# A ViT block with sparse experts on one core: a third row buffer, weight copies spread over two units, and two products of the front moved

## The chip, the cores and the metric

One core of a Trainium2 chip runs the whole program. The metric is the device time of one execution in microseconds.

## The reference

128 images of 64x64 pixels are cut into 16 patches each and embedded in 192 columns; with one class token an image has 17 rows, so there are 2,176 rows. A linear attention (elu+1 features, 12 heads of 16 columns, within each image) and a feed-forward layer of sparse experts follow, each behind a layer norm and added to its input:

```
h = concat(cls_tok, patches @ W.T + b + pos)                  # 128 x 17 x 192
q, k = elu(q) + 1, elu(k) + 1                                  # of layernorm(h) @ w_qkv.T
kv = einsum('bhsd,bhse->bhde', k, v); z = 1 / einsum('bhsd,bhd->bhs', q, k.sum(-2))
h = h + einsum('bhde,bhsd,bhs->bhse', kv, q, z) @ w_proj.T + b_proj
x = layernorm(h)                                               # the FFN input, X2 in the kernel
logits_fk = (x @ W_fk + b_fk) @ emb_fk_n.T                     # 128 neurons; logits_rk alike
w_fk = top4(softmax(logits_fk)), divided by its sum + 1e-8     # w_rk alike
y = sum_n w_fk[n] * (x @ f_know[n])                            # f_know[n]: 192 x 128
out = h + sum_n w_rk[n] * (y @ r_know[n])                      # r_know[n]: 128 x 192
```

Only the four chosen neurons of a row contribute, so each row is multiplied with 4 of 128 matrices in the feature half and 4 of 128 in the restore half.

## The kernel before

**The front.** The rows are cut into 19 tiles of 7 images (119 rows; the last has 34). `step(i, j)` is written once per engine and runs for i = 0 to 23; it is a pipeline of six stages, so that in step i tile i is embedded, tile i-1 gets its queries, keys and values, tile i-2 its attention, tile i-3 its projection, tile i-4 its FFN input and logits, and tile i-5 its four best neurons. The order of the work on each engine is the order of the code in `step`; semaphores alone (`need`) tie the engines together. On TensorE the order in a step is: turn of Y (L418), embedding (L425), S, the keys with the queries (L433), denominators (L441), projection (L448), queries and keys (L455), values V (L459), turn of the FFN input X2 (L465), the inverses spread over columns, RD (L472), the middle product of the FFN's logits (L480), attention output O (L489), logits (L494). ScalarE empties X2T at L639, RD at L643 and the middle product at L647; VectorE adds the embedding's bias at L805, which frees the PSUM bank that the turn of X2 shares, and inverts the denominators at L851.

**Slots.** The tiles are two segments: 0 to 8 and 9 to 18. Within a segment every (row, chosen neuron) pair gets a slot in a list sorted by neuron; the slots of a neuron start at a block of 32 rows. Each neuron has one fixed block; what overflows goes to spare blocks, whose neuron is only known at run time (`ETAB`). Lists are cut into chunks of 512 rows: 8 fixed and 9 spare chunks, in the order fixed, spare, fixed, spare, ..., and one spare chunk at the end (`ORDER`). A chunk is two units, so a stage has 34.

**GpSimd** moves rows between tiles and lists with indirect DMAs, four for each tile (one per chosen neuron): scatter of X2 into the lists (L1091), gather of the feature results (L1097), scatter of their weighted sum h, gather of the restore results. Its own order of these is fixed: for each segment it waits until the feature stage is stored, then gathers tile t and scatters h of tile t-2 in turn. The gather of tile t waits until VectorE has combined tile t-3 (three buffers in `G`).

**Stages.** There are four: feature 0, feature 1, restore 0, restore 1 (stage and segment). In each, SyncE loads the rows of a chunk into `XB` (2 buffers, L376, one DMA) and stores the results of a chunk from `YB` (2 buffers, L381); `load(c + 2)` stands ahead of `store(c)`, waits until the rows of chunk c have been turned, and is therefore issued behind `store(c - 1)`, which waits for that chunk's last evacuation. TensorE turns a unit's rows (L560), ScalarE copies them to `XBT` (L690), TensorE multiplies four blocks of 32 rows with their neurons' weights, twice per unit (L578), and ScalarE copies the product to `YB` (L698). In ScalarE's order `turned(u + 1)` stands ahead of `product(u)`.

**Spare weights.** A spare block's weights lie somewhere in `W`, at an address read from `ETAB`. TensorE takes them from a copy: a set is the weights of four blocks (half a unit), 36 sets a stage, and `spare_weights` copies sets in pairs (L333) into the buffers `WS`, which are cut out of what is left of `ROOM`, `G` and `X2`: five in a feature stage, ten in a restore stage. A set waits until TensorE has used the set that held its buffer. Every fourth pair of feature stage 0, every third of feature stage 1, every second of restore stage 0 and every third of restore stage 1 is copied by ScalarE (`by_act`), two pairs ahead and both sets at once, behind `product(u)`; the others by VectorE. VectorE copies all of feature stage 0's ahead of its first combine (`beside`), those of feature stage 1 in five parts behind the combines of tiles 0 to 4, those of restore stage 0 in six parts behind the combines of tiles 13 to 18 (`late` = 13, where it first waits for the restore weights), and those of restore stage 1 in nine parts ahead of `finish` of tiles 0 to 8. A combine of tile t (L999 to L1005) waits for its four gathers. `finish` (L1022) adds the restore results to H.

**Weights.** The feature weights lie in the lower and upper half of `W`; the restore weights (12 MB, L395) are loaded by SyncE over them once feature stage 1's last product is done.

Of the kernel before, what the change touches and what calls it, by code (L numbers as in the profile page):

```python
# [36 lines left out]
AHEAD = 2  # L37
MAXB = -(-max(TOKS) // BS)
# [40 lines left out]
def vit_block(nc, xt_d, wt_d, bias_d, wqkv_d, wproj_d, bproj_d, wmid_d, bmid_d, emb_d, f_d, r_d, const_d, out_d):  # L79
# [4 lines left out]
    with ctx:  # L84
# [28 lines left out]
        XB = ROOM[:, 0:2 * 4 * D].rearrange("p (j c) -> p j c", j=2)  # L113
# [35 lines left out]
        def front(parts, shape, dt=f32):  # L149
# [84 lines left out]
            rows_in0 rows_in1 rows_T rows_T_evac mm_done mm_evac stored0 stored1 w_ready_dve w_ready_act w_used  # L234
# [5 lines left out]
        class Stage:  # L240

            def __init__(self, n, src, dst):
# [5 lines left out]
                at = 2 * 4 * D  # L248
# [70 lines left out]
        def spare_weights(eng, copy, kind, signal, st, first, count):  # L319
            at = 4 * first  # L320
            _, e = nc.values_load_multi_w_load_instructions(ETAB[0:1, st.rest + 2 * st.seg, at:at + 4 * count], engines=[kind],  # L321
                                                            min_val=0, max_val=(NN - 1) * st.wcol,
                                                            skip_runtime_bounds_check_because="ETAB is clamped to the last neuron")
            for k in range(first, first + count):
                before = k - len(st.WS)
                if before < 0:
                    need(eng, "mm_done", st.unit0)
                elif before % 2 == 0:
                    eng.wait_ge(S["w_used"], (st.set0 + before) // 2 + 1)
                else:  # L330
                    eng.wait_ge(S["mm_done"], st.unit0 + [u for u in range(UNITS) if st.spare_set(u, 1) == before][0] + 1)
                for b in range(4):
                    last = copy(st.WS[k % len(st.WS)][:, b * st.wcol:(b + 1) * st.wcol], W[0:st.m, ds(e[4 * (k - first) + b], st.wcol)])  # L333
                last.then_inc(S[signal], 1)
# [7 lines left out]
        def _(sp):  # L342
# [29 lines left out]
            def experts(st):  # L372
                def load(c):
                    g = st.chunk0 + c
                    need(sp, "rows_T", 2 * (g - 1))
                    sp.dma_start(XB[:, g % 2, 0:4 * st.width].rearrange("p (g d) -> p g d", g=4), chunk(st.src, ORDER[c])).then_inc(S[f"rows_in{g % 2}"], 16)  # L376
# [31 lines left out]
        def _(pe):  # L408
# [3 lines left out]
            def step(i, j):  # L412
# [14 lines left out]
                if on(i, 2):  # L427
                    need(pe, "qmask_ready", b + 1)
                    need(pe, "yT_evac", a + 1 if on(i, 1) else b + 1)
                    for r in range(3):  # L430
# [3 lines left out]
                        last.then_inc(S["s_done"], 1)  # L434
                    need(pe, "qks_ready", b + 1)
# [39 lines left out]
                if on(i, 4):  # L475
                    need(pe, "x2T_evac", d + 1)
                    need(pe, "log_evac", d)
                    need(pe, "o_rec", capped(b + 1))
                    for cc in range(2):
                        last = mm(PE_MID, WMID[:, cc], X2T[:, jd, cc], start=(cc == 0), stop=(cc == 1))  # L480
                    last.then_inc(S["mid_done"], 1)
# [69 lines left out]
            def experts(st):  # L551
                def turn(u):
                    g = st.unit0 + u
                    c = g // 2
                    if u % 2 == 0:
                        pe.wait_ge(S[f"rows_in{c % 2}"], 16 * (c // 2) + 16)
                    need(pe, "rows_T_evac", g - 1)
                    for t in range(2 * st.na):
                        at = (u % 2 * 2 * st.na + t) * st.m
                        last = tr(PB[g % 2][0:st.m, t * 128:(t + 1) * 128], XB[:, c % 2, at:at + st.m], ID)  # L560
# [610 lines left out]
```

## Time and profile before

| | us |
|---|---|
| median of 3 runs | 706.8 |
| lowest, highest | 702.19, 716.58 |
| the profiled execution's own time | 710.79 |
| its span, first to last instruction | 708.9 |

Busy time over the span: TensorE 457.5 us (65%), VectorE 358.0 (51%), ScalarE 263.0 (37%), GpSimd 410.1 (58%); mean granted clock of TensorE 0.787. The shares are means over stretches that have little in common: the front until about 228 us, slots and the first scatter until 292, feature stage 0 from 295.9 to 364.2, feature stage 1 from 378 to 446.6, the load of the restore weights from 447.4 to 483.5, restore stage 0 until 569, restore stage 1 from 577 to 645, the last gathers from 648 to the end. The stretches are read one by one in the views below: busy time per stretch, the engines' timelines with what ended each idle time, and the waits of TensorE added up within a stage. PE is TensorE, PEld its weight loads, ACT ScalarE, DVE VectorE, POOL GpSimd. A bracket behind an instruction gives the engine's idle time ahead of it and what released it; "issue" means nothing that the profile shows.

### The profile page before, as it was taken

How to read it: one execution, taken by the hardware profiler on the slowest of the kernel's cores; microseconds unless marked ns; L12 is line 12 of the kernel's file. 1: busy time of each engine (PE TensorE's matmuls, PEld its weight loads, DVE VectorE, ACT ScalarE, POOL GpSimd, SP SyncE). 2: the span in 40 equal slices, each digit the busy share in tenths (PEclk: the TensorE clock that was granted, in tenths of full speed). 3: DMA queues.
4: the chain of work that ended last, by engine and by line, in shares of the span. 5: the costliest groups of instructions: out<-in, count | busy, mean ns of one | idle time of the engine just before them, and what ended most of it. 6: DMA issues, size and time to landing. Idle time of an engine off the chain costs nothing.

```text
span 708.9 us, 16750 instructions
## 1 busy us (share of the span) xinstructions
PE 457.5 (65%) x5651; PEld 332.2 (47%) x5651; DVE 358.0 (51%) x1327; ACT 263.0 (37%) x767; POOL 410.1 (58%) x631
## 2 busy tenths in 40 slices
PE   3899999999995754388867898002177736772000
PEld 3788888888773432266645566001033313331000
DVE  4568888888845599834316335002323426630322
ACT  1334454445433000156645566102067716652000
POOL 2245555545623277777227775776777777713774
PEclk8899999999966555599998789655589969986555
DMA  7222222220097982467546655896166637764331
GB/s 216 87 87 88 71 59 86 86 86 21 24 417 317 207 232 73 134 217 243 185 140 176 196 179 184 322 417 216 46 207 222 230 116 231 254 193 139 86 90 39
DMA packets 42560, 117.25 MB, mean 165 GB/s; under 512 B 9070, under 2 KB 13836, under 8 KB 40252
## 3 DMA queue, kind: packets, MB, share of 16 engines
q1 hardware_dynamic: 28380, 80.69, 36.0%
q0 software_dynamic: 12544, 22.33, 10.6%
q10 hardware_dynamic: 1568, 13.37, 4.5%
q8 instruction: 37, 0.61, 0.4%
q14 instruction: 31, 0.25, 0.1%
HBM read 68.69 MB, written 49.29 MB: 166 GB/s over the span
## 4 chain that ended last, share of the span: by engine, by line
PE 20%; issue 15%; POOL 11%; DMA 10%; ACT 6%; DVE 3%; ACTq 1%; POOLq 1%; SPq 0%; DVEq 0%
PE PB L578 13%; POOL xs L1091 6%; DMA ROOM<-xs 5%; PE PB L560 5%; POOL G L1097 5%; DMA G<-ys,IDX 2%; ACT W L333 2%; ACT ROOM L698 1%; ACT XBT L690 1%; ACT ROOM L333 1%; ACT X L333 1%; ACTq L321 1%; DMA G<-zs,IDX 0%; DMA xs<-X,IDX 0%; ACT G L333 0%
## 5 line engine op out<-in xcount | busy, mean ns | idle before, releaser
L560 PE MATMUL PB<-CST,ROOM 128*96 128x128 f32 (+1 forms) x408 | 82.7, 320 | 91.4 <-DMA ROOM<-xs 51.7
L578 PE MATMUL PB<-W,XBT 128*32 128x192 f32 (+1 forms) x2112 | 109.3, 342 | 47.5 <-ACT XBT L690 26.3
L560 PEld LDWEIGHTS PB<-CST,ROOM 128*96 128x96 f32 (+1 forms) x408 | 45.7, 145 | 133.6 <-issue 80.3
L1097 POOL DMA_INDIRECT G<-zs,IDX x76 | 77.8, 1023 | 47.5 <-issue 47.1
L1097 POOL DMA_INDIRECT G<-ys,IDX x76 | 77.8, 1024 | 47.4 <-DMA ys<-ROOM 24.5
L578 PEld LDWEIGHTS PB<-W,XBT 128*32 128x32 f32 (+1 forms) x2112 | 60.2, 120 | 79.0 <-issue 36.6
L1091 POOL DMA_INDIRECT xs<-X,IDX x76 | 76.1, 1001 | 35.8 <-issue 34.3
L1091 POOL DMA_INDIRECT xs<-HSTG,IDX x76 | 76.2, 1002 | 31.3 <-issue 24.4
L698 ACT COPY ROOM<-PB 128x256 f32<-128x256 f32 (+1 forms) x136 | 57.7, 425 | 96.1 <-PE PB L578 96.1
L690 ACT COPY XBT<-PB 96x512 f32<-96x512 f32 (+1 forms) x136 | 64.8, 476 | 41.8 <-PE PB L560 39.2
L1022 DVE SCALAR_TENSOR_TENSOR H<-G,WQ,H 119x192 f32<-119x192 f32 (+1 forms) x76 | 31.8, 418 | 75.0 <-DMA G<-zs,IDX 73.0
L999 DVE TENSOR_SCALAR HSTG<-G,WQ 119x128 f32<-119x128 f32 (+1 forms) x19 | 5.7, 301 | 98.5 <-DMA G<-ys,IDX 98.5
L425 PE MATMUL PB<-W 128*119 128x192 f32 x228 | 45.2, 353 | 7.1 <-DMA W<-xt 7.1
L333 ACT COPY W<-W 128x192 f32 x120 | 31.9, 347 | 41.7 <-DMA W<-rknow 36.5
L1044 POOL TENSOR_TENSOR W<-W 119x1 f32<-119x1 f32 x38 | 8.5, 223 | 65.8 <-DVE W L827 54.2
L425 PEld LDWEIGHTS PB<-W 128*119 128x119 f32 x228 | 41.2, 202 | 7.0 <-DMA W<-bias 7.0
L333 DVE COPY W<-W 128x192 f32 x168 | 34.0, 274 | 17.6 <-PE PB L578 11.6
L626 ACT ACTIVATE W<-PB 96x476 f32<-96x476 f32 x19 | 10.7, 566 | 77.7 <-PE PB L455 77.7
L831 DVE TENSOR_TENSOR W<-PB,CST 119x476 f32<-119x476 f32 x57 | 36.6, 643 | 1.2 <-PE PB L433 1.2
L455 PE MATMUL PB<-W 96*96 96x119 f32 x304 | 36.7, 276 | 0.0
L333 DVE COPY X<-W 96x256 f32 x80 | 19.8, 308 | 32.4 <-PE PB L578 31.6
L455 PEld LDWEIGHTS PB<-W 96*96 96x96 f32 x304 | 35.9, 173 | 0.2
(167 smaller groups left out, 880.6 us busy)
## 6 DMA issues: line engine op xcount, KB each, us to landing
xs<-G ACTq DMA_DIRECT2D x2, 6528.0 KB, 26.3
ROOM<-xs SPq DMA_DIRECT2D x34, 384.0 KB
zs<-ROOM SPq DMA_DIRECT2D x34, 384.0 KB
W<-rknow SPq DMA_DIRECT2D x4, 3072.0 KB, 22.5
ys<-ROOM SPq DMA_DIRECT2D x34, 256.0 KB
ROOM<-xs SPq DMA_DIRECT2D x34, 256.0 KB
W<-xt SPq DMA_DIRECT2D x19, 357.0 KB, 3.3
W<-fknow SPq DMA_DIRECT2D x16, 384.0 KB, 3.9
```

The lines of the kernel that those rows point to most:

```text
L333: last = copy(st.WS[k % len(st.WS)][:, b * st.wcol:(b + 1) * st.wcol], W[0:st.m, ds(e[4 * (k - first) + b], st.wcol)])
L425: last = mm(PE_E, XT[:, j, k], WT[:, k], start=(k == 0), stop=(k == KC - 1))
L455: last = mm(PE_QK[:, m], WQKV[:, cc, m * HC:(m + 1) * HC], YT[:, ja, cc], start=(cc == 0), stop=(cc == 1))
L560: last = tr(PB[g % 2][0:st.m, t * 128:(t + 1) * 128], XB[:, c % 2, at:at + st.m], ID)
L578: last = mm(PB[2 + n % 4][b * BS:(b + 1) * BS, g * st.n:(g + 1) * st.n], XBT[0:st.m, n % 2, col:col + BS], w[:, at:at + st.n], start=(cc = ...
L626: A(EX, PE_QK, ACT.Exp)
L690: nc.scalar.copy(XBT[0:st.m, n % 2, 0:width], PB[n % 2][0:st.m, 0:width]).then_inc(S["rows_T_evac"], 1)
L698: nc.scalar.copy(st.YB[:, g % 2, u % 2 * 2 * st.n:(u % 2 + 1) * 2 * st.n], PB[2 + n % 4][:, 0:2 * st.n]).then_inc(S["mm_evac"], 1)
L831: V.tensor_tensor(SM[:, r].rearrange("p c e t -> p (c e) t"), PE_S[r].rearrange("p c e t -> p (c e) t"), IMASK.rearrange("p (o t) -> p o t ...
L1022: last = V.scalar_tensor_tensor(H[0:n, t], G[0:n, j, k], WQ[0:n, t, 1, k:k + 1], H[0:n, t], ALU.mult, ALU.add)
L1091: pool.indirect_dma_start(out=dst, out_offset=bass.IndirectOffsetOnAxis(ap=IDX[0:n, t, q, k:k + 1], axis=0), in_=src[0:n], in_offset=None, ...
L1097: pool.indirect_dma_start(out=G[0:n, t % 3, k, 0:cols], out_offset=None, in_=src, in_offset=bass.IndirectOffsetOnAxis(ap=IDX[0:n, t, q, k: ...
```

## The change

Four things change together; the numbers computed stay the same.

1. `XB` gets a third buffer (`NX = 3`) with a semaphore of its own; `load(c + 3)` stands ahead of `store(c)`. `YB` and the weight buffers begin 768 columns later in `ROOM`, which leaves one place there in place of two: the feature stages have four weight buffers instead of five, the restore stages still ten.
2. ScalarE copies one set behind a unit and the second set of the pair behind the next unit. The addresses of both are read ahead of the first.
3. In the front, the turn of X2 and its evacuation come behind S and ahead of the denominators (on ScalarE ahead of the exponentials); the middle product comes behind V, ahead of RD, and its evacuation ahead of RD's.
4. `late` is the first tile of segment 1, so VectorE copies restore stage 0's spare weights in ten parts behind the combines of tiles 9 to 18, and waits for the restore weights behind the combine of tile 9.

```
-        XB = ROOM[:, 0:2 * 4 * D].rearrange("p (j c) -> p j c", j=2)
+        XB = ROOM[:, 0:NX * 4 * D].rearrange("p (j c) -> p j c", j=NX)
-                at = 2 * 4 * D
+                at = NX * 4 * D
...
+        def spare_starts(kind, st, k):
+            return nc.values_load_multi_w_load_instructions(ETAB[0:1, st.rest + 2 * st.seg, 4 * k:4 * k + 8], engines=[kind], ...)[1]
...
                 def load(c):
                     g = st.chunk0 + c
-                    need(sp, "rows_T", 2 * (g - 1))
+                    need(sp, "rows_T", 2 * (g - NX + 1))
...
-                load(0)
-                load(1)
+                for c in range(NX):
+                    load(c)
                 for c in range(CHUNKS):
-                    if c + 2 < CHUNKS:
-                        load(c + 2)
+                    if c + NX < CHUNKS:
+                        load(c + NX)
                     store(c)
...
                         last.then_inc(S["s_done"], 1)
+                if on(i, 4):
+                    need(pe, "x2_ready", d + 1)
+                    need(pe, "emb_evac", capped(i + 1))
+                    for cc in range(2):
+                        last = tr(PE_X2T[:, cc], X2P[:, jd, cc * HC:(cc + 1) * HC], ID[0:P, 0:P])
+                    last.then_inc(S["x2T_done"], 1)
+                if on(i, 2):
                     need(pe, "qks_ready", b + 1)
...
                     last.then_inc(S["v_done"], 1)
                 if on(i, 4):
-                    need(pe, "x2_ready", d + 1)
-                    need(pe, "emb_evac", capped(i + 1))
-                    for cc in range(2):
-                        last = tr(PE_X2T[:, cc], X2P[:, jd, cc * HC:(cc + 1) * HC], ID[0:P, 0:P])
-                    last.then_inc(S["x2T_done"], 1)
+                    need(pe, "x2T_evac", d + 1)
+                    need(pe, "log_evac", d)
+                    need(pe, "o_rec", capped(b + 1))
+                    for cc in range(2):
+                        last = mm(PE_MID, WMID[:, cc], X2T[:, jd, cc], start=(cc == 0), stop=(cc == 1))
+                    last.then_inc(S["mid_done"], 1)
                 if on(i, 2):
                     need(pe, "o_rec", b + 1)
...
-                def weights(p):
-                    if 2 * p < SETS and st.by_act(2 * p):
-                        spare_weights(act, nc.scalar.copy, mybir.EngineType.Activation, "w_ready_act", st, 2 * p, 2)
+                def weights(p, half):
+                    if p < SETS // 2 and st.by_act(2 * p):
+                        if half == 0:
+                            starts[p] = spare_starts(mybir.EngineType.Activation, st, 2 * p)
+                        spare_weights(act, nc.scalar.copy, "w_ready_act", st, 2 * p + half, starts[p][4 * half:4 * half + 4])
...
                     product(u)
-                    if st.spare_set(u, 0) is not None:
-                        weights(st.spare_set(u, 0) // 2 + AHEAD)
+                    weights(pair(u - 1) + AHEAD, 1)
+                    weights(pair(u) + AHEAD, 0)
...
-            early, late = CUTS[1] - 4, CUTS[1] + 4
+            early, late = CUTS[1] - 4, CUTS[1]
```

## Rows read from the trace of the kernel before

**Rows 1.** Stretches: us, busy of PE, PEld, DVE, ACT, POOL, then clock, DMA, GB/s.
```profile
109.20:158.60 49.40, 49.28 (x490) 42.44 (x489) 40.49 (x151) 22.84 (x75) 26.38 (x85) 1.00 0.25 76
295.90:364.20 68.30, 59.53 (x1224) 44.64 (x1224) 27.03 (x112) 41.10 (x100) 36.16 (x36) 0.91 0.64 199
378.00:446.60 68.60, 58.20 (x1144) 42.65 (x1144) 31.13 (x120) 42.77 (x109) 48.55 (x48) 0.88 0.59 178
447.40:483.50 36.10, 0.00 (x0) 0.00 (x0) 1.34 (x4) 0.00 (x0) 27.76 (x28) 0.50 0.99 402
485.50:569.00 83.50, 49.34 (x612) 23.49 (x612) 26.93 (x109) 42.66 (x133) 63.49 (x64) 0.76 0.52 168
577.00:645.00 68.00, 47.96 (x612) 23.57 (x612) 30.48 (x116) 38.88 (x116) 36.05 (x35) 0.85 0.65 208
648.10:708.90 60.80, 0.00 (x0) 0.00 (x0) 16.73 (x40) 0.00 (x0) 40.66 (x40) 0.50 0.30 80
```

**Rows 2.** Timeline, one front step: start, us, engine, line, operation, [idle before <-releaser].
```profile
105.85 0.36 DVE L805 TENSOR_TENSOR H<-PB,W 119x192 f32 x1 [0.37 <-PE PB L425]
...
109.12 0.51 DVE L851 RECIPROCAL W<-PB 64x60 f32<-64x60 f32 x1
...
110.30 0.75 PEld L472 LDWEIGHTS PB<-W,CST 64*96 64x96 f32 x8 [0.17 <-issue]
...
110.78 0.38 ACT L639 COPY W<-PB 96x238 f32<-96x238 f32 x1
...
111.22 0.52 PEld L480 LDWEIGHTS PB<-W 96*128 96x128 f32 x4 [0.17 <-ACT W L639]
```

**Rows 3.** Timeline of GpSimd, 364 to 650.
```profile
367.39 1.06 POOL L1097 DMA_INDIRECT G<-ys,IDX  x1 [24.52 <-DMA ys<-ROOM]
...
429.08 1.02 POOL L1091 DMA_INDIRECT xs<-HSTG,IDX  x1 [3.46 <-DVE HSTG L1005]
...
442.26 1.07 POOL L1091 DMA_INDIRECT xs<-HSTG,IDX  x1 [2.87 <-DVE HSTG L1005]
...
468.23 1.04 POOL L1097 DMA_INDIRECT G<-ys,IDX  x1 [0.30 <-issue]
...
486.31 1.02 POOL L1091 DMA_INDIRECT xs<-HSTG,IDX  x1 [2.71 <-issue]
...
648.18 1.00 POOL L1097 DMA_INDIRECT G<-zs,IDX  x1 [24.59 <-issue]
```

**Rows 4.** TensorE's waits, feature stage 0: total us, times, longest us.
```profile
PE PB L560 <- DMA ROOM<-xs: 19.4, 5, 17.4
PE PB L578 <- ACT XBT L690: 6.5, 4, 1.8
```

**Rows 5.** TensorE's waits, feature stage 1.
```profile
PE PB L578 <- ACT XBT L690: 7.1, 5, 2.2
...
PE PB L560 <- DMA ROOM<-xs: 3.2, 5, 1.7
```

**Rows 6.** TensorE's waits, restore stage 1.
```profile
PE PB L560 <- DMA ROOM<-xs: 18.1, 7, 11.1
PE PB L578 <- ACT XBT L690: 8.6, 5, 2.4
```

**Rows 7.** Timeline around one pair of ScalarE's weight copies, feature stage 0.
```profile
338.33 2.55 ACT L333 COPY G<-W 96x256 f32 x8 [0.42 <-issue]
...
340.79 0.57 ACT L690 COPY XBT<-PB 96x512 f32<-96x512 f32 x1
...
341.42 1.68 PE L578 MATMUL PB<-W,XBT 96*32 96x128 f32 x32 [1.79 <-ACT XBT L690]
```

**Rows 8.** Timeline of VectorE and TensorE: last feature copy, combine 9, restore stage 0.
```profile
439.21 0.89 DVE L333 COPY X<-W 96x256 f32 x4 [4.78 <-PE PB L578]
...
483.76 0.28 DVE L999 TENSOR_SCALAR HSTG<-G,WQ 119x128 f32<-119x128 f32 x1 [21.79 <-DMA G<-ys,IDX]
...
511.55 1.70 PE L578 MATMUL PB<-W,XBT 128*32 128x192 f32 x16 [20.69 <-DVE W L333]
```

More of the change, by code:

```diff
@@ L317, in seg, with spare_weights @@
             return sum(t >= c for c in CUTS[1:])
-        def spare_weights(eng, copy, kind, signal, st, first, count):
-            at = 4 * first
-            _, e = nc.values_load_multi_w_load_instructions(ETAB[0:1, st.rest + 2 * st.seg, at:at + 4 * count], engines=[kind],
+        def spare_starts(kind, st, k):
+            return nc.values_load_multi_w_load_instructions(ETAB[0:1, st.rest + 2 * st.seg, 4 * k:4 * k + 8], engines=[kind],
                                                             min_val=0, max_val=(NN - 1) * st.wcol,
[L323 to L334, printed above, removed]
+                                                            skip_runtime_bounds_check_because="ETAB is clamped to the last neuron")[1]
+        def spare_weights(eng, copy, signal, st, k, starts):
+            before = k - len(st.WS)
+            if before < 0:
+                need(eng, "mm_done", st.unit0)
+            elif before % 2 == 0:
+                eng.wait_ge(S["w_used"], (st.set0 + before) // 2 + 1)
+            else:
+                eng.wait_ge(S["mm_done"], st.unit0 + [u for u in range(UNITS) if st.spare_set(u, 1) == before][0] + 1)
+            for b in range(4):
+                last = copy(st.WS[k % len(st.WS)][:, b * st.wcol:(b + 1) * st.wcol], W[0:st.m, ds(starts[b], st.wcol)])
+            last.then_inc(S[signal], 1)
         def pair_sem(i, j):
@@ L622, in step @@
                     softmax(e, je)
+                if on(i, 4):
+                    need(act, "x2T_done", d + 1)
+                    need(act, "mid_done", d - 1)
+                    nc.scalar.copy(X2T[:, jd], PE_X2T).then_inc(S["x2T_evac"], 1)
                 if on(i, 1):
@@ L636, in step @@
                 if on(i, 4):
-                    need(act, "x2T_done", d + 1)
-                    need(act, "mid_done", d - 1)
-                    nc.scalar.copy(X2T[:, jd], PE_X2T).then_inc(S["x2T_evac"], 1)
+                    need(act, "mid_done", d + 1)
+                    need(act, "log_done", d - 1)
+                    A(MID[:, jd], PE_MID, ACT.Identity, bias=BMID[:, 0:1]).then_inc(S["mid_evac"], 1)
                 if on(i, 2):
@@ L698, in product, with pair @@
                     nc.scalar.copy(st.YB[:, g % 2, u % 2 * 2 * st.n:(u % 2 + 1) * 2 * st.n], PB[2 + n % 4][:, 0:2 * st.n]).then_inc(S["mm_evac"], 1)
-                def weights(p):
-                    if 2 * p < SETS and st.by_act(2 * p):
-                        spare_weights(act, nc.scalar.copy, mybir.EngineType.Activation, "w_ready_act", st, 2 * p, 2)
+                starts = {}
+                def weights(p, half):
[3 more added lines that the diff above has]
+                        spare_weights(act, nc.scalar.copy, "w_ready_act", st, 2 * p + half, starts[p][4 * half:4 * half + 4])
+                def pair(u):
+                    return SETS if u < 0 or st.spare_set(u, 0) is None else st.spare_set(u, 0) // 2
                 for p in range(AHEAD):
-                    weights(p)
+                    weights(p, 0)
+                    weights(p, 1)
                 turned(0)
@@ L978, in beside @@
                     if not st.by_act(k):
-                        spare_weights(dve, V.tensor_copy, mybir.EngineType.DVE, "w_ready_dve", st, k, 2)
+                        starts = spare_starts(mybir.EngineType.DVE, st, k)
+                        spare_weights(dve, V.tensor_copy, "w_ready_dve", st, k, starts[0:4])
+                        spare_weights(dve, V.tensor_copy, "w_ready_dve", st, k + 1, starts[4:8])
             dve.wait_ge(S["etab_ready"], 1)
```

19 lines of the change are left out of this document (5 added, 14 removed).

## The prediction

> **What bounds the kernel now.** I read the stretches first, then GpSimd's timeline, then TensorE's waits inside the stretches. In the front, TensorE is busy 49.28 of 49.40 us at clock 1.00 [rows 1], so a wait can only be taken from it if it is one of its own small gaps. The expert stages look alike at first sight: TensorE is busy 59.53 of 68.30 us in feature stage 0, 58.20 of 68.60 in feature stage 1, 49.34 of 83.50 in restore stage 0 and 47.96 of 68.00 in restore stage 1 [rows 1]. But they don't weigh the same, and GpSimd's queue tells why [rows 3]. It starts gathering at 367.39, when feature stage 0 has been stored, and then issues bunches of four indirect transfers, a gather and a scatter for each tile, without rest until the last scatter lands and restore stage 1 can start at 577.0. In between it idles three times beyond the usual 0.30 us: 3.46, 2.87 and 2.71 us. From 367.39 to 468.23 there are 18 bunches, so (100.84 - 5.7)/18 = 5.3 us each. After 577 the end is set by restore stage 1: GpSimd sits 24.59 us idle until its output is stored (648.18), and 40 gathers follow to 708.9, in which TensorE does nothing [rows 1, 3].
>
> So the path is: front, feature stage 0, GpSimd's queue, restore stage 1, last gathers. Feature stage 1 matters only through VectorE: it copies that stage's spare weights between its combines, and the two stalls of 3.46 and 2.87 us are waits for a combine [rows 3]; the last of these copies had itself waited 4.78 us for TensorE to free a buffer [rows 8]. Restore stage 0 isn't on the path, although TensorE idles 20.69 us in it [rows 8]: its last spare weights follow the combine of tile 18, close to 562, whatever the beginning does, and it ends at 569, while GpSimd scatters until about 575.5.
>
> **Front.** The turn of X2 goes from behind V to behind S, the middle product from behind the inverses to ahead of them; each ScalarE evacuation moves with it. Nothing is added. ScalarE's copy of X2T starts at 110.78, after the exponentials, and TensorE's middle product starts behind it with 0.17 us of idle [rows 2]; placed earlier, the copy is long done. Per step at most 0.17 us, half of the time hidden behind L472: I take 0.07 x 15 full steps = 1 us. What is now early must have its inputs: the turn needs VectorE's L805, which ends 0.36 us after 105.85 while TensorE is still in S, and the middle product needs L851, done at 109.63, 0.67 us before L472 began [rows 2]. Bounds: 15 x 0.17 = 2.5 gained; if the turn, now ahead of the keys' product, delays the exponentials by its length (estimated at 0.3 us, what lies between L851's end and L472's start less V's tail) and that reaches the next Y through VectorE, 15 x 0.3 = 4.5 lost. **A = -1.**
>
> **Third row buffer.** Until now chunk c+2's rows are asked for when chunk c-1 is evacuated; with three, chunk c+3's. A unit costs TensorE 59.53/34 = 1.75 us in feature stage 0 and 47.96/34 = 1.41 in restore stage 1 [rows 1]. The load gains a whole chunk (two units: 3.5 and 2.8 us) and the bytes stay the same; SyncE's queue issues the same 17 loads and 17 stores a stage, and a load is still behind no store that it wasn't behind. TensorE's waits for rows are 19.4 us in feature stage 0, of which 17.4 is the start, so 2.0 [rows 4]; 3.2 in feature stage 1 [rows 5]; 18.1 - 11.1 = 7.0 in restore stage 1 [rows 6]. The longest single wait of feature stage 1 (1.7 us) is shorter than the 3.5 us gained, and restore stage 1's six average 1.2 us against 2.8, so I take all.
>
> **Spread copies.** ScalarE copied two sets at once: in the one shown, 2.55 us of copies, then the turned rows' evacuation 0.57, and TensorE waited 1.79 [rows 7]. Halved, the first evacuation comes 1.27 us sooner, so about 0.5 us of wait is left; in the next unit 0.37 + 1.3 + 0.57 us of ScalarE with its gaps, some 2.3 us, stand against a unit of 1.75 us, which leaves 0.6. Together 1.1 in place of 1.79; I take 0.5 saved a pair of sets. There are 4 such pairs in feature stage 0, 6 in feature stage 1, 6 in restore stage 1. Bounds: nothing (the same work on ScalarE), or all waits for it, 6.5, 7.1 and 8.6 us [rows 4 to 6].
> Feature stage 0, on the path: 2.0 + 4 x 0.5. **B = -4** (0 to -8.5).
>
> **Four weight buffers for five** (room goes to the third row buffer). A spare chunk takes exactly four sets, so set k now waits for set k-4, half a unit (0.5 us) later than k-5, or past a fixed chunk. With alternating chunks two fixed units (3.5 us) lie between a buffer's release and its next use, and a copy takes about 1 us (0.89 in [rows 8]), so TensorE isn't held. It does delay VectorE's last copies before combines 4 and 5 by 0.5 us. Against that, TensorE reaches these units earlier: rows 2.3 and 2.7 us (the waits up to there), ScalarE 4 and 5 x 0.5. Net 3.8 and 4.7 us. GpSimd's stalls are 3.46 and 2.87, less 0.30 each: 3.2 + 2.6 = 5.7 to be had; the first goes, and of the sum 4.7 is reached. **C = -4.7** (-5.7 to 0; worse below).
>
> **Restore copies moved from combine 13 to combine 9.** VectorE now waits for the restore weights behind combine 9, and combines 10 to 18 are queued behind that. Before, the weights take 36.1 us from 447.4 [rows 1], and combine 9's rows also land only at 483.76 because the transfers share the engines [rows 8]; so the wait costs nothing by itself. GpSimd wants combine 10 only after gathers 9 to 11, scatter 9 and gather 12, 20 issues or 26 us after 468.23: 494, against 483.5 + 1.5 (combine 9) + 2.2 (a pair copied) + 1.5 = 489. The cover is 5 us, and grows by the relative shift: the weights' load starts 4.0 + 3.2 + 3.0 = 10.2 us earlier, GpSimd's gather 9 only 4.0 + 4.7 = 8.7. Gone, the cover would turn each further us into one at the end. Restore stage 0 starts earlier, but its end stays tied to combine 18: priced at nothing, as the 6 us of cover to GpSimd's last scatter show.
> The stall of 2.71 at 486.31 is a wait for combine 9, thus for the weights' load: it shrinks with 10.2 - 8.7 = 1.5. **D = -1.5** (0 to -2.4).
>
> **Restore stage 1, on the path:** rows 7.0 + ScalarE 6 x 0.5 = 10. What is late next: the copies that VectorE makes between `finish` steps, paced by GpSimd's gathers (8 x 5.2 us after 577), and the store that must land before an output buffer is used again, since there are still two. I give 2 back. **E = -8** (0 to -16). Its end moves the gathers at 648.18 one for one; they stay 60.8 us.
>
> **Sum.** -1 - 4 - 4.7 - 1.5 - 8 = -19.2. The profiled execution took 710.8 us (span 708.9 and 1.9 around it), so it becomes 691.6. It is slower than the median shown (706.8) but inside 702.2 to 716.6; the mean of the four is 709.1, and less 19.2 that is 690. I predict **690 us**. About 2% is what a measurement of this kernel tells from no change; against 706.8 that is 692.7, so this forecast lies just past it.
>
> **Rivals.**
> 1. *The rows land no sooner.* The engines are 0.64 and 0.65 busy in feature stage 0 and restore stage 1, with scatters or gathers beside [rows 1]; a load asked earlier would then compete with the store and share its delay. Against it: during the weights' load the same engines reach 402 GB/s, in restore stage 1 208 [rows 1]. Left are A, the ScalarE halves (2, and 2 of C, 3 in E less 1): 709.1 - 7 = 702. The Trainium skill ("DMA: Bandwidth & Descriptors", Issuing engines are not separate DMA queues) says that transfers of all issuing engines run on the same 16 engines and interleave; by that rule a deeper prefetch buys issue time, not bandwidth, which is this rival; the longest landing that the trace shows, during the weights' load, agrees that they share.
> 2. *The clock rises too.* TensorE is at clock 0.85 in restore stage 1 and 0.91 in feature stage 0, against 1.00 in the front without gaps [rows 1]. If waits gone bring restore stage 1 to 0.95, its 47.96 busy us become 43: 5 us more, and 1 to 2 in the feature stage: 684. The Trainium skill ("TensorE: Matmul & The Clock Gate", HAM oscillation) says that idle gaps between bursts make the clock fall back, and that the cold start is paid again each time; the stage clocks above agree in direction.
> 3. *Slower: VectorE becomes the bound through the lost weight buffer.* Place: its copies in both feature stages. Its last one waited 4.78 us for TensorE [rows 8], so it has no lead to lose. If each of the 28 + 24 sets then holds TensorE by the 0.5 us that its buffer is freed later, feature stage 0 gets 14 us longer, and 12 us go to GpSimd's stalls; A and E stay, B to D vanish: 709.1 + 26 - 9 = 726. It decides where copy plus release exceeds the two fixed units of 3.5 us; a copy of about 1 us speaks against it.
>
> **Chances.** Forecast 0.50, rival 1 0.22, rival 2 0.17, rival 3 0.08, something else 0.03. The forecast's own range by its bounds is 682 to 700, with some 0.7 of it below 692.7. Faster by over 2%: 0.35 + 0.17 + 0.03 = 0.55; slower by over 2%: 0.09; within 2%: 0.36. The range of 8 in 10 takes in rival 1 and most of rival 2: 680 to 704.
>
> **What would show it.** A: the front's step shorter than 9.9 us, no idle ahead of L480. Row buffers: TensorE's waits for ROOM<-xs inside the stages near nothing. Spread: ScalarE's copies in fours, waits of 0.5 to 0.7 us twice in place of one of 1.8. C, D: GpSimd without the three stalls between the first gather and the last scatter. E: 648.18 - 577.0 = 71.2 us becomes about 63. Restore stage 0 starts without its 20.69 us wait and still ends with combine 18. It is wrong if TensorE waits for VectorE's copies in the feature stages, if a combine after 9 is late for its scatter, or if the store's landing holds ScalarE in restore stage 1.

## The result, and the profile after

The changed kernel takes 682.58 us (median of 4, 681.85 to 683.76), the kernel before 706.55 (median of 4). The medians are 24 us apart. The ratio is 0.968, 95% interval 0.964 to 0.973: faster. Ratios in this document leave out executions that took over 1.5% longer than the shortest of their kernel, here the one of 716.58 us of the kernel before. I had predicted 690, between 680 and 704. The profiled execution took 683.76 us, its span is 681.8, 27.1 less than before.

Cut at the events that the prediction used, the two traces compare like this. The ends of the stretches are: SyncE's first load of feature rows, GpSimd's first gather, SyncE's first load of restore stage 1, GpSimd's first gather from it, the end.

| stretch | before | after | difference | predicted |
|---|---|---|---|---|
| front, slots, first scatter | 292.5 | 287.2 | -5.2 | A: -1 |
| feature stage 0 | 74.9 | 65.9 | -9.0 | B: -4 |
| GpSimd's queue | 209.6 | 203.2 | -6.4 | C + D: -6.2 |
| restore stage 1 | 71.2 | 64.7 | -6.4 | E: -8 |
| last gathers | 60.7 | 60.7 | 0 | 0 |

The middle one is read from GpSimd's timeline of the changed kernel (columns as in [rows 2]); all other idle times between the first gather and 621.09 are the usual 0.30 us:

```profile
353.17 1.06 POOL L1109 DMA_INDIRECT G<-ys,IDX  x1 [14.78 <-DMA ys<-ROOM]
...
444.38 0.97 POOL L1103 DMA_INDIRECT xs<-HSTG,IDX  x1 [1.69 <-DVE HSTG L1017]
445.94 0.97 POOL L1103 DMA_INDIRECT xs<-HSTG,IDX  x1 [0.59 <-issue]
...
621.09 1.00 POOL L1109 DMA_INDIRECT G<-zs,IDX  x1 [18.42 <-issue]
```

All three stalls of [rows 3] are gone, also the one of 2.71 ahead of the scatter of tile 9. What is there now, 1.69 and 0.59 us, is a new one, one tile earlier: ahead of the scatter of tile 8, which waits for the combine of that tile. These are the starts of combine 8, before and after:

```profile
460.53 0.29 DVE L999 TENSOR_SCALAR HSTG<-G,WQ 119x128 f32<-119x128 f32 x1 [16.35 <-DMA G<-ys,IDX]
```

```profile
442.15 0.29 DVE L1011 TENSOR_SCALAR HSTG<-G,WQ 119x128 f32<-119x128 f32 x1 [17.29 <-DMA G<-ys,IDX]
```

Before, the load of the restore weights began at 447.40, just ahead of the gathers of tile 8 (issued from 447.52 to 451.49); combine 8 began 9.0 us behind the last of them, and the scatter, at 463.13, had no wait. In the changed kernel the load began at 422.88, 4.6 us ahead of these gathers (427.44 to 431.41), and combine 8 began 10.7 us behind the last.

What TensorE does in the front and in three stages (columns as in [rows 1]; the first feature stage's window begins ahead of its first rows):

```profile
109.20:158.60 49.40, 49.40 (x496) 42.91 (x496) 41.12 (x151) 23.20 (x78) 26.89 (x86) 1.00 0.26 77
288.20:351.20 63.00, 55.85 (x1224) 42.16 (x1224) 27.94 (x115) 40.58 (x100) 38.91 (x38) 0.95 0.73 228
359.20:422.90 63.70, 54.64 (x1180) 40.49 (x1180) 32.27 (x124) 43.73 (x113) 49.06 (x49) 0.95 0.65 196
557.40:618.10 60.70, 46.54 (x612) 22.93 (x612) 30.26 (x116) 38.06 (x116) 34.90 (x35) 0.86 0.72 232
```

The clock is 0.95 in the feature stages, where it had been 0.91 and 0.88 [rows 1]. TensorE's waits in feature stage 0, then in restore stage 1:

```profile
PE PB L562 <- DMA ROOM<-xs: 17.3, 1, 17.3
PE PB L580 <- ACT XBT L692: 3.3, 8, 0.7
```

```profile
PE PB L562 <- DMA ROOM<-xs: 11.2, 1, 11.2
PE PB L580 <- ACT XBT L692: 10.2, 11, 1.9
```

In both stages one wait for rows is left, the start. In feature stage 0, four waits for ScalarE of up to 1.8 us [rows 4] have become eight of up to 0.7; in restore stage 1, 8.6 us of them [rows 6] are 10.2 now. Feature stage 0 gained 2.0 + 3.2 = 5.2 of its 9.0 us in waits; the rest is TensorE's busy time for the same 1,224 products, 55.85 for 59.53 us [rows 1].

Restore stage 0 went as forecast in its end: it is waiting for VectorE's copies in five places (the longest 12.1 us) instead of one of 20.7, and its last product begins at 547.15, behind the combine of tile 18 at 540.92 and the copy that follows.

### The profile page after: what moved, and what is told of

The parts are those of the page before. It is cut to its first block, busy times and chain, and to the rows that moved or that the text cites. A ratio compares the mean times of both kernels' runs of the same rounds, so it can differ in the third digit from the quotient of the medians.

```text
span 681.8 us, 16750 instructions
## 1 busy us (share of the span) xinstructions
PE 445.1 (65%) x5651; PEld 322.4 (47%) x5651; DVE 357.5 (52%) x1327; ACT 259.4 (38%) x767; POOL 410.3 (60%) x631
## 4 chain that ended last, share of the span: by engine, by line
POOL 22%; issue 19%; PE 11%; DMA 7%; ACT 3%; DVE 3%; POOLq 1%; ACTq 1%; DVEq 0%; SPq 0%
POOL G L1109 12%; POOL xs L1103 10%; PE PB L580 7%; PE PB L562 3%; DMA G<-ys,IDX 3%; DMA zs<-ROOM 1%; DMA ROOM<-xs 1%; ACT XBT L692 1%; ACT ROOM L700 1%; ACT X L334 1%; ACT W L334 0%; DMA G<-zs,IDX 0%; DMA xs<-X,IDX 0%; DVE RA L929 0%; DVE RA L927 0%
## 5 line engine op out<-in xcount | busy, mean ns | idle before, releaser
L580 PE MATMUL PB<-W,XBT 128*32 128x192 f32 (+1 forms) x2112 | 107.6, 337 | 50.9 <-DVE W L334 27.8
L562 PE MATMUL PB<-CST,ROOM 128*96 128x128 f32 (+1 forms) x408 | 79.8, 311 | 72.8 <-issue 39.9
L580 PEld LDWEIGHTS PB<-W,XBT 128*32 128x32 f32 (+1 forms) x2112 | 58.1, 118 | 84.3 <-issue 40.0
L562 PEld LDWEIGHTS PB<-CST,ROOM 128*96 128x96 f32 (+1 forms) x408 | 44.1, 141 | 112.0 <-issue 90.9
L334 ACT COPY W<-W 128x192 f32 x120 | 33.3, 351 | 41.4 <-DMA W<-rknow 36.5
L334 DVE COPY ROOM<-W 96x256 f32 x60 | 14.8, 304 | 52.8 <-PE PB L580 50.7
L632 ACT ACTIVATE W<-PB 96x476 f32<-96x476 f32 x19 | 10.7, 563 | 55.3 <-PE PB L463 55.3
## 6 DMA issues: line engine op xcount, KB each, us to landing
W<-rknow SPq DMA_DIRECT2D x4, 3072.0 KB, 22.7
```

The lines of the kernel that those rows point to most:

```text
L580: last = mm(PB[2 + n % 4][b * BS:(b + 1) * BS, g * st.n:(g + 1) * st.n], XBT[0:st.m, n % 2, col:col + BS], w[:, at:at + st.n], start=(cc = ...
L632: A(EX, PE_QK, ACT.Exp)
```

## The experiments

Stretches are those of the table, each from the one profiled execution of its kernel. How far they move by themselves is to be seen from the executions in which nothing that bears on a stretch was changed: feature stage 0 took 74.9, 73.9, 74.0 us, GpSimd's queue 209.6 and 206.7, restore stage 1 71.2, 72.2, 72.6, 69.5. Two kernels with the changed kernel's restore stage 1 took 64.7 and 62.6 in it, two with the spread copies and two row buffers 64.8 and 67.9. So a difference of 3 us in the last two stretches shows nothing by itself.

The profiled execution isn't always a typical one either. That of the spread alone took 684.39 us where its four others took 689.7 to 690.7; that of the third row buffer alone took 707.23, the longest of its ten (median 702.7); that of the kernel before took 710.79 (median 706.55). The stretches of the first are too short by some 5 us in all, those of the other two too long by 4 to 5; the ratios aren't touched by this.

**The four parts, each alone on the kernel before.** First the front's order (part 3 of the change, on TensorE and ScalarE):

```
                         last.then_inc(S["s_done"], 1)
+                if on(i, 4):
+                    need(pe, "x2_ready", d + 1)
...
                     last.then_inc(S["v_done"], 1)
                 if on(i, 4):
-                    need(pe, "x2_ready", d + 1)
+                    need(pe, "x2T_evac", d + 1)
```

> The front's reordering alone. Theory 1 (the front gave its 5.1 us by its order: 0.12 us a full step and a shorter run-out): first scatter of X2 near 239 instead of 243.9, total 5 us shorter, ratio 0.993. Theory 2 (the order gives only the gap of 0.12 us a step, and the rest was the clock of that one execution): 1.5 to 2 us shorter, ratio 0.997 to 0.998, and the run-out from the last full step to the first scatter as long as before. In both, the stages behind the front keep their lengths (74.9 us from feature stage 0's first load to the first gather, 71.2 in restore stage 1).

Ratio 0.997 (0.992 to 1.002). The step is shorter, as the queue of SyncE shows, which sends for a tile's input once per step (before, then this kernel; ten steps lie between the rows):

```profile
66.13 0.35 SPq L357 DMA_DIRECT2D W<-xt  x1
...
165.32 0.35 SPq L357 DMA_DIRECT2D W<-xt  x1
```

```profile
63.98 0.35 SPq L357 DMA_DIRECT2D W<-xt  x1
...
161.93 0.35 SPq L357 DMA_DIRECT2D W<-xt  x1
```

(165.32 - 66.13)/10 = 9.92 us a step before, 9.80 here, and 9.80 in the changed kernel; 9.92 in all three kernels below, whose front has its old order. That is 0.12 x 15 = 1.8 us. Most of the rest of the front's 5.2 us isn't the order's: the first load of feature rows came at 284.3 here, but at 287.2 and 287.7 in two kernels with the old order, and at 292.4 in a third. Over all kernels whose stretches are compared here that load came at 284.2 to 287.2 with the new order (six, median 284.6) and at 287.2 to 292.5 with the old (seven, median 287.7), so the order may be worth some 3 us; that the run-out has a part of it is not shown. The large differences go with the clock in the run-out, from the last input to the first scatter (old order, 80.4, 74.5 and 78.7 us long; rows only, spread only, before):

```profile
163.60:244.00 80.40, 67.68 (x498) 52.19 (x498) 49.96 (x208) 25.70 (x89) 27.28 (x89) 0.71 0.57 206
```

```profile
164.35:238.85 74.50, 60.86 (x497) 46.88 (x498) 49.88 (x208) 25.43 (x89) 27.16 (x87) 0.80 0.62 224
```

```profile
165.30:244.00 78.70, 65.07 (x497) 50.21 (x498) 49.91 (x208) 25.68 (x89) 27.22 (x89) 0.75 0.59 211
```

The same products (497 or 498 recorded) keep TensorE busy for 67.7, 60.9 and 65.1 us at 0.71, 0.80 and 0.75.

The third row buffer with its four weight buffers (part 1):

```
+NX = 3
-                    need(sp, "rows_T", 2 * (g - 1))
+                    need(sp, "rows_T", 2 * (g - NX + 1))
```

> The third row buffer alone, with the four weight buffers that come with it. Theory 1 (waits for rows go, and TensorE's clock stays up because of that): feature stage 0 from its first load to the first gather falls from 74.9 to about 70, GpSimd's stalls fall by about 2, restore stage 1 from 71.2 to about 64; total 12 to 14 us shorter, ratio 0.981. Theory 2 (only the waits in the rows go, 2.0, 2, and 7.0 less what the store takes): 9 us, ratio 0.987. Rival (the lost weight buffer binds): feature stages no shorter, VectorE's copies ahead of TensorE's waits, ratio 0.99 or more.

Ratio 0.997 (0.994 to 1.001), so neither of the first two theories by its total, and the third by its ratio, but VectorE isn't what TensorE waits for. Stretches: feature stage 0 74.1 us, the queue 211.6, restore stage 1 66.6. Restore stage 1's waits:

```profile
PE PB L561 <- DMA ROOM<-xs: 9.2, 1, 9.2
...
PE PB L579 <- ACT XBT L691: 12.9, 6, 2.5
```

Against [rows 6], the waits for rows are gone (9.2 is the start, itself 1.9 shorter), but those for ScalarE are 12.9 us instead of 8.6. In the three other kernels that left this stage alone they were 8.1, 10.0 and 10.4 (one weight buffer fewer, the front's order, the restore copies), so 2.5 to 4.8 us of them came with the buffer. And GpSimd's stalls are longer:

```profile
428.67 1.02 POOL L1092 DMA_INDIRECT xs<-HSTG,IDX  x1 [4.26 <-DVE HSTG L1006]
...
444.39 1.07 POOL L1092 DMA_INDIRECT xs<-HSTG,IDX  x1 [5.46 <-DVE HSTG L1006]
```

The spread alone (part 2):

```
-                    if st.spare_set(u, 0) is not None:
-                        weights(st.spare_set(u, 0) // 2 + AHEAD)
+                    weights(pair(u - 1) + AHEAD, 1)
+                    weights(pair(u) + AHEAD, 0)
```

> ScalarE's weight copies one set behind each unit alone, two row buffers, five weight buffers. Theory 1 (halving helps where a unit is long and a set's copies fit beside it, so in the feature stages, and does nothing or harm in restore stage 1, where a set takes 1.4 us and a unit 1.2): TensorE's waits for ScalarE's XBT copies fall from 6.5 to about 3.3 in feature stage 0 and rise from 8.6 to about 10 in restore stage 1; total 4 us shorter, ratio 0.994. Theory 2 (it helps in all stages by 0.5 us a pair, as predicted): 7 us, ratio 0.990.

Ratio 0.981 (0.975 to 0.988): two to three times what either theory expected. Stretches 67.5, 202.2 and 64.8 us, and of GpSimd's stalls 0.58 and 0.61 us are left. By this trace the part alone has the changed kernel's gain in all three within 1.6 us; but it is the fastest of its five executions by 5.3 us, and the ratios, 0.981 against 0.968, leave some 9 us to the other parts. The timeline shows one pair, to be held against [rows 7]:

```profile
328.05 1.33 ACT L333 COPY G<-W 96x256 f32 x4 [0.30 <-issue]
...
329.28 0.57 ACT L690 COPY XBT<-PB 96x512 f32<-96x512 f32 x1
...
329.91 1.08 PE L578 MATMUL PB<-W,XBT 96*32 96x128 f32 x32 [0.44 <-ACT XBT L690]
330.02 1.33 ACT L333 COPY G<-W 96x256 f32 x4
...
331.25 0.58 ACT L690 COPY XBT<-PB 96x512 f32<-96x512 f32 x1
...
331.88 1.08 PE L578 MATMUL PB<-ROOM,XBT 96*32 96x128 f32 x32 [0.32 <-ACT XBT L690]
...
333.46 0.32 PE L578 MATMUL PB<-G,XBT 96*32 96x128 f32 x4
```

Two waits of 0.44 and 0.32 stand for one of 1.79, less than the 1.1 of the prediction, and no product of these rows takes longer than 1.08 us. Before, the products behind this wait took 1.68 and 1.60 us, and the turn between them 1.09 for 0.64:

```profile
337.97 1.08 PE L578 MATMUL PB<-W,XBT 96*32 96x128 f32 x32
338.98 0.64 PE L560 MATMUL PB<-CST,ROOM 128*96 128x128 f32 x4
341.42 1.68 PE L578 MATMUL PB<-W,XBT 96*32 96x128 f32 x32 [1.79 <-ACT XBT L690]
343.02 1.09 PE L560 MATMUL PB<-CST,ROOM 128*96 128x128 f32 x4
344.04 1.60 PE L578 MATMUL PB<-ROOM,XBT 96*32 96x128 f32 x32
345.57 0.64 PE L560 MATMUL PB<-CST,ROOM 128*96 128x128 f32 x4
```

Not every such wait was followed by slow products. Of the four in this stage (1.47, 1.78, 1.79 and 1.48 us) the first was also followed by them, some 2 us later, the second and fourth were not:

```profile
309.14 1.08 PE L578 MATMUL PB<-W,XBT 96*32 96x128 f32 x32 [1.47 <-ACT XBT L690]
...
311.33 1.10 PE L578 MATMUL PB<-ROOM,XBT 96*32 96x128 f32 x16
...
326.11 1.08 PE L578 MATMUL PB<-W,XBT 96*32 96x128 f32 x32 [1.78 <-ACT XBT L690]
327.12 0.64 PE L560 MATMUL PB<-CST,ROOM 128*96 128x128 f32 x4
```

The two slow places cost about 1.6 us each. In feature stage 0 of the five kernels that copy whole pairs, with no products added, and whose traces are compared here (the one before, the front's order, the row buffer, the restore copies, one weight buffer fewer) there are 16 waits for ScalarE of 1.47 to 1.87 us, and 11 of them were followed by such a place, at 1.1 to 1.6 us each. In the four with spread copies (the changed one, the spread alone, the changed one with two row buffers, and with the old front) no wait inside this stage was, and none for ScalarE was longer than 0.65 us. Of this part's 7.4 us in feature stage 0, 3.7 are then waits for ScalarE (6.5 to 2.8) and 3.0 TensorE's busy time (59.53 to 56.52).

Restore stage 0's copies behind combines 9 to 18 (part 4):

```
-            early, late = CUTS[1] - 4, CUTS[1] + 4
+            early, late = CUTS[1] - 4, CUTS[1]
```

> Restore stage 0's copies behind combines 9 to 18 alone. Prediction's step (costs and gives nothing, since restore stage 0's end hangs on combine 18): ratio 0.997 to 1.003, TensorE's first wait for VectorE's copies in restore stage 0 gone, its end still near 569. Rival (VectorE held at the restore weights makes combine 10 late for its scatter, the 5 us of cover used up): a GpSimd idle time ahead of a scatter after 486, up to 5 us longer, ratio up to 1.007.

Ratio 1.000 (0.996 to 1.005), stretches 74.0, 210.7, 69.5. The prediction's zero holds. TensorE's one wait of 20.7 us for VectorE's copies in restore stage 0 became four, 18.6 us in all; no scatter behind that of tile 9 is late.

**The clock by itself.** TensorE was given something to do in the wait:

```
+                    if held(u):        # the unit that waits for a pair of ScalarE's copies
+                        for _ in range(24):
+                            mm(PB[7][:, 0:128], UB[:], ONES[:], start=True, stop=True)
                     pe.wait_ge(S["rows_T_evac"], n + 1)
```

> The kernel before, with 24 small bf16 products (128 columns each, into a bank nobody reads) put in TensorE's queue just where it waits for ScalarE behind a pair of weight copies; ScalarE's work, buffers and order are as before. Theory 1 (the pair of copies costs twice: about 1.8 us of wait, and then products at the lower clock, 1.68 in place of 1.08 us, because TensorE stood still): with TensorE kept busy the clock in feature stage 0 rises from 0.90 to about 0.95 and total time falls by 6 to 12 us, ratio 0.983 to 0.992, with no wait taken away. Theory 2 (spreading gains only by shorter waits): the clock column may change, the time doesn't, ratio 0.998 or more; slower by up to 25 x 1.3 us if the products don't fit into the waits.

Ratio 0.994 (0.991 to 0.998): 4 us, less than expected of theory 1, but clear of 1, with ScalarE's work unchanged and 576 products more; the interval just reaches both theories. The mean granted clock of the whole execution was 0.813 to 0.824 in all ten, against 0.783 to 0.797 in the thirteen of the kernel before. One such place, then the window of feature stage 0 and its waits:

```profile
316.42 1.32 ACT L333 COPY X<-W 96x256 f32 x4 [0.64 <-issue]
...
317.33 1.50 PE L572 MATMUL PB<-ONES,UB 128*128 128x128 bf16 x24
...
317.65 1.32 ACT L333 COPY ROOM<-W 96x256 f32 x4
318.87 0.57 ACT L698 COPY XBT<-PB 96x512 f32<-96x512 f32 x1
...
319.50 1.08 PE L586 MATMUL PB<-W,XBT 96*32 96x128 f32 x32 [0.66 <-ACT XBT L698]
```

```profile
288.80:357.50 68.70, 61.13 (x1320) 47.79 (x1320) 28.62 (x115) 41.39 (x100) 38.42 (x38) 0.96 0.67 209
```

```profile
PE PB L560 <- DMA ROOM<-xs: 19.9, 6, 17.5
PE PB L586 <- ACT XBT L698: 1.2, 3, 0.7
```

The clock is 0.96, and the product behind the place takes 1.08 us, as it does behind all four such places of the stage. Feature stage 0 takes 71.7 us, against 73.9 to 74.9 without the products: 2 to 3 of its 9.0 us were the clock's. In restore stage 1 (71.7 for 71.2) nothing came of it, although the clock is 0.89 there; that the added products, 144 of them, cost what they gave is an argument, not shown.

The Trainium skill ("TensorE: Matmul & The Clock Gate", HAM oscillation) says that gaps between bursts throw the clock back. The 1.79 us wait with 1.68 and 1.60 us products behind it, and the 0.44 and 0.32 us waits with none, agree with it; the 1.78 us wait with 1.08 us behind it shows that a gap of this length doesn't always do so.

**One part taken out of the changed kernel**, each time by putting the lines above back. Without the spread:

> The changed kernel with ScalarE's two sets copied at once again. Theory 1 (the spread carries most of the gain, through waits and clock): ratio 0.99 to 0.995, TensorE's waits for XBT copies at 6.5 to 7 us in feature stage 0 with single waits of 1.9, clock 0.90. Theory 2 (the parts add up only together, the third row buffer has its share once the rest is there): ratio 0.98.

Ratio 0.980 (0.973 to 0.987): more gain is left than the 0.99 to 0.995 of theory 1, and theory 2's figure is met. The three other parts alone come to 0.997 x 0.997 x 1.000 = 0.994, so something of them shows only together, or it lies in the intervals. (The profiled execution of this kernel took 700.75 us, its three others 689.7 to 696.0, so its stretches aren't compared.)

With two row buffers and five weight buffers:

> The changed kernel with two row buffers and five weight buffers. Theory 1 (the third buffer is worth nothing once the copies are spread, since the stretches with spread copies alone were as short: 67.5, 202.2 and 64.8 us against 65.9, 203.2 and 64.7): ratio as the changed kernel's, 0.966 to 0.972. Theory 2 (it brings the 9 us of waits for rows): 0.98.

Ratio 0.973 (0.967 to 0.979): between the two theories; its interval takes in most of the first's range and ends just short of the second's 0.98. Stretches 68.2, 205.1, 67.9: with the third buffer they are 2.3, 1.9 and 3.2 us shorter, the last two of a size that such a stretch can move by itself. The waits of restore stage 1 are clearer:

```profile
PE PB L561 <- DMA ROOM<-xs: 21.5, 12, 11.4
PE PB L579 <- ACT XBT L691: 5.5, 6, 1.4
```

Less the start, that is 10.1 us for rows and 5.5 for ScalarE; with the third buffer it is 0 and 10.2. Nearly half of what the buffer takes off the waits for rows comes back as waits for ScalarE.

With the front's old order:

> The changed kernel with the front's old order. Theory 1 (the order gives 0.12 us a full step and no more): step 9.92 in place of 9.80 us, ratio 0.970 to 0.972. Theory 2 (the front's 5.1 us are the order's): 0.975 or more, and feature stage 0's first load at 292.

Ratio 0.970 (0.963 to 0.976), first load of feature rows at 287.2 as in the changed kernel: theory 1. Its stretches are 66.6, 204.2 and 62.6; the last is 2.1 us shorter than in the changed kernel, with the same instructions in it.

**The lost weight buffer.** The kernel before with one place in `ROOM` left out:

```
                 self.WS = [h[:, i * size:(i + 1) * size] for h in homes for i in range(h.shape[1] // size)]
+                if not self.rest:
+                    del self.WS[1]
```

> The kernel before with one weight buffer fewer in the feature stages (one of the two in ROOM is left out), nothing else. Theory 1 (the lost buffer is what made GpSimd's two stalls grow from 3.46 and 2.87 us to 4.26 and 5.46 with the third row buffer): stalls of about 4 and 5 us, the stretch from the first gather to restore stage 1's first load 2 to 3 us longer than 209.6, feature stage 0 and restore stage 1 unchanged, ratio 1.002 to 1.005. Theory 2 (the stalls grew because TensorE ran at a lower clock in that execution): no longer than before, ratio 0.998 to 1.002.

Ratio 1.001 (0.997 to 1.006), queue 208.3 us with stalls of 1.49 and 3.78 us: theory 2. The fifth buffer alone isn't missed. The stalls vary by themselves: 0.94 and 2.85 us with the front's order alone, 2.85 and 4.20 with the restore copies alone. Why they were longer still with the third row buffer alone (4.26 and 5.46 us; feature stage 1 ran at clock 0.83 there and 0.88 here) is argued from the clock, not shown.

**What is left: ScalarE.** The changed kernel with fewer pairs on ScalarE:

```
-                self.share = (4, 3, 2, 3)[n]
+                self.share = (99, 3, 2, 6)[n]      # second kernel: (99, 3, 2, 99)
```

> The changed kernel, with ScalarE copying no pair in feature stage 0 and every sixth pair instead of every third in restore stage 1; VectorE copies the rest. If what is left in these stages is TensorE's wait for ScalarE (3.3 and 10.2 us), feature stage 0 goes from 65.9 to 63 and restore stage 1 from 64.7 to about 60: 6 to 8 us, ratio 0.957 to 0.960. Rival (VectorE becomes late in its turn: four buffers in feature stage 0, and copies behind each finish in restore stage 1): waits for VectorE in place of those for ScalarE, ratio 0.968 or more.

> As the last one, with no pair copied by ScalarE in restore stage 1 either. First theory: restore stage 1 at 56 to 58 us, ratio 0.953 to 0.956. Rival: VectorE needs 4 x 0.83 for the copies and 1.8 for the finish of each tile, 5.1 of the 5.2 us in which GpSimd gathers one, so TensorE waits for it: restore stage 1 no shorter than with every sixth pair, ratio 0.960 or more.

With every sixth pair the ratio is 0.952 (0.945 to 0.959), 672.3 us: better than both kernels. Stretches 64.4, 203.2, 58.7. Restore stage 1 shrank by 6.0 us where 4.7 were expected. Feature stage 0 shrank by 1.5 where 2.9 were expected: TensorE waits for nothing inside it any more, but it was at the lower clock for longer behind the start (a product begun 4.7 us behind its first still took 1.94 us; in the changed kernel one begun at 4.3 us took 1.08), and its busy time is 57.48 us for 55.85. With none in restore stage 1 the ratio is 0.955 (0.947 to 0.964), as expected of the first theory in number, but not by its path: restore stage 1 takes 60.5 us, longer than with every sixth pair, and its waits are now for VectorE, which is the rival:

```profile
PE PB L580 <- DVE W L334: 4.9, 4, 2.1
PE PB L580 <- ACT XBT L692: 1.1, 1, 1.1
```

**The third row buffer once more**, taken out of the faster kernel:

> The kernel with ScalarE copying no pair in feature stage 0 and every sixth in restore stage 1, but with two row buffers and five weight buffers. Theory 1 (the third row buffer is only worth something where nothing else holds TensorE, since until then its gain turns into waits for ScalarE): single waits for rows of up to 1.7 us come back in both stages, restore stage 1 at 62 to 65 us in place of 58.7, feature stage 0 at 66, ratio 0.960 to 0.965. Theory 2 (the third buffer is worth nothing also here): ratio 0.950 to 0.956, 58 to 60 us.

Ratio 0.970 (0.959 to 0.980), stretches 67.5, 202.9, 67.8: theory 1, and beyond its size. Its waits in restore stage 1, then those of the kernel with three row buffers:

```profile
PE PB L561 <- DMA ROOM<-xs: 22.7, 10, 10.7
PE PB L579 <- ACT XBT L691: 1.0, 1, 1.0
```

```profile
PE PB L562 <- DMA ROOM<-xs: 11.9, 2, 11.4
PE PB L580 <- ACT XBT L692: 6.8, 7, 1.8
```

12.0 us of waits for rows (22.7 less the start, 10.7) stand against 0.5 (11.9 less 11.4); the waits for ScalarE went the other way, 1.0 to 6.8. The buffer that changed nothing measurable on the kernel before is worth 9 us in this stretch and 3 in feature stage 0 here. (The kernel without it has the fifth weight buffer too.) It holds the other way round too: with two row buffers, taking pairs from ScalarE brought nothing measurable (0.970 for 0.973, stretches 67.5, 202.9, 67.8 for 68.2, 205.1, 67.9), with three it brought 0.952 for 0.968.

## Why the prediction was right, and where its steps were not

The path was right: front, feature stage 0, GpSimd's queue, restore stage 1, last gathers. Each stretch but the last got shorter, the last stayed at 60.7, and the total fell inside the range. But 682.6 is nearer to the 684 of the second rival (the clock rises too) than to the forecast's 690. The steps:

- **A, -1.** The order is worth 1.8 us by its steps, within the bound of 2.5, and some 3 by the medians of the first load. The measured -5.2 of the stretch is in large part not the order's: kernels with the old order came within 0.6 us of it, and it follows the clock of the run-out.
- **Third row buffer.** This step failed: it took all row waits as gain, 2.0, 3.2 and 7.0 us. Alone the buffer gave 0.8 us in feature stage 0 (1.6 with the spread copies, by the means of two kernels each) and 4.6 in restore stage 1, of which 1.9 are a shorter start, and 0.997 in all. The waits for rows did go, but in restore stage 1 the next wait, for ScalarE, was longer by 4.3 (2.5 to 4.8 by the other kernels; by 4.7 between the two kernels with spread copies). The prediction named VectorE's copies and the store as late next; it was ScalarE.
- **Spread copies.** The place was right, the size was not: 0.5 us a pair was worked out from the waits. In feature stage 0 alone 4 pairs brought 7.4 us, 1.8 each on average: in the pair shown the waits went from 1.79 to 0.76, not to 1.1, and the slow products behind two of the four waits went too. **B** was mis-sized by this term, -4 for -9.0. The mechanism stood among the rivals (the clock rises too, 0.17), at 1 to 2 us for this stage; TensorE's busy time fell by 3.7, and filling the waits showed 2 to 3.
- **Four weight buffers.** No harm, as said: leaving the buffer out alone made no difference. The slower rival (0.08) is out.
- **C + D, -6.2.** The sum held (-6.4), and the cause was shared out wrongly: rows and spread were given about equal parts of feature stage 1's gain. The spread alone brought 7.4 (4.5 with the front and the restore copies), the third buffer alone nothing (211.6 for 209.6). **D** was wrong in its step: counted from the first gather, the weights' load came 10.3 us earlier and gather 9 4.3, a relative shift of 6.0 where 1.5 was forecast. The stall of 2.71 went whole, and a new one of 1.69 and 0.59 us came ahead of scatter 8, now that the load begins 4.6 us ahead of that tile's gathers instead of 0.1. That the sum came out is luck.
- **Copies moved to combine 9.** Priced at nothing, measured 1.000.
- **E, -8.** Measured -6.4, and -8.6 in the kernel with the front's old order, whose restore stage 1 is the same: as good as the measurement. But it isn't made up as forecast: spread alone -6.4 or -3.3 (in the two kernels that have it without the buffer), rows alone -4.6. The predicted gain of 3.0 in ScalarE's waits came with two row buffers (8.6 us became 6.3 and 5.5) and was gone with three (10.2). Of the second rival's 5 us by the clock, 5.2 came with the spread alone (TensorE busy 42.81 us for 47.96, clock 0.92), 1.4 in the changed kernel (46.54).

So the total was near although two terms were far off: A and B together were forecast at -5 and measured at -14.2, which E gave back by 1.6 in this pair of traces. The forecast was 7 us high: its gain of 19.2 us was 5 short of the 24 between the medians, and its starting point of 709.1 lay 2.6 above the median before. The first rival, that the rows land no sooner, is excluded: with the third buffer the row waits of restore stage 1 fall from 10.1 to 0 us, with ScalarE relieved from 12.0 to 0.5. That transfers can hold each other up isn't excluded by this: combine 8 began 10.7 us behind its last gather instead of 9.0, with more of the weights' load beside it.

Open: what is left of the other three parts when they act together (0.980 without the spread, against 0.994 for the product of the three alone) wasn't settled.

## What to carry to other kernels

Price a wait with what the engine does behind it: read the duration of the next few instructions, not just the idle time, above all on TensorE. When two waits alternate in one loop, deepening the buffer of one moves a part of the time to the other; take the lumps out of the engine that serves the other wait, and judge the buffer only together with that. And give each part of a change its own measurement, since a good total can hide a wrong split; and before a stretch of one trace is compared, see how far it moves in kernels that left it alone.

## What the runs showed of the hardware

A wait of 1.79 us in the middle of a stage that was otherwise busy was followed by products of 1.68 and 1.60 us where 1.08 is usual, thus partly at the lower of the clock's two levels (1.2 GHz for 2.4). Of 16 such waits, 1.47 to 1.87 us, 11 were followed by slow products and 5 were not, in the same stage of five kernels; of the waits for ScalarE of up to 0.65 us with spread copies none was. Filling the waits with products of no use kept the clock up. The same products of the front's run-out took from 60.9 to 67.7 us of TensorE's time in different kernels with the same instructions in it, at a mean clock of 0.80 to 0.71. Differences of 5 us in that stretch can't be told from the state of the clock in a single trace.
